# FP8 rounding in the last stage: half-width steps, a subtraction in two runs, and two graphs side by side

## The chip, the cores and the metric

The kernel runs on one core of a Trainium2 chip. Its engines are TensorE (PE in the profile, with weight loads apart as PEld), VectorE (DVE), ScalarE (ACT), GpSimd (POOL) and SyncE (SP, which issues the transfers here). The metric is the device time of one execution in microseconds, and lower is better.

## The reference

Four layers follow one another on x, of 32 graphs with 256 nodes and 256 features: an attention layer over an adjacency, an LSTM, three layers of graph attention with a feed-forward network, and the last stage, in which the change lies. That one is a matmul in an FP8 format, with one scale for all of x and one for the weight:

```python
x2d = _layernorm(x).reshape(-1, K)
x_scale = FP8_MAX / jnp.maximum(jnp.max(jnp.abs(x2d)), 1e-12)
x_fp8 = jnp.clip(x2d * x_scale, -FP8_MAX, FP8_MAX).astype(jnp.float8_e4m3fn)
...
res = jnp.matmul(x_fp8.astype(jnp.float32), w_fp8.astype(jnp.float32).T)
x = x + res * (1.0 / x_scale * (1.0 / w_scale))
```

## The kernel before

The last stage is `last_phase`. It holds all of x and its normalised form (`t.nodes`, in the tile `seq`) on the chip, and works on one graph at a time: 128 partitions by 2 x 256 numbers. The 32 graphs run as 16 pairs; of every tile there are two, picked by `i`, the graph's place in its pair.

The rounding to FP8 is arithmetic. VectorE scales and clips a value (`val`, L1801), takes its exponent by a bitwise operation (L1804), makes from that a large number, the step (`step_of`, L1807), whose last place is as wide as the FP8 spacing, and adds it to the value (`total`, L1811). The addition rounds. The step is taken off again by TensorE: `subtract` (L1779) multiplies each 128 x 128 block of `total` by the identity and the same block of `step_of` by minus the identity, and sums both in PSUM (`turn_bank`, the rows' `q_T`), which also transposes the block. ScalarE copies the result to bf16 (`xqT`, L1758). TensorE multiplies it by the rounded weight (`multiply`, L1788, `q_O`), ScalarE scales the product (`product`, L1763), GpSimd adds x (`res`, L1751), and SyncE stores `res`.

No planner is at work: each engine has a loop written out by hand and waits on semaphores. VectorE runs `quantise` for graph after graph. TensorE and ScalarE use `staggered`: the early part of a graph comes ahead of the late part of the graph before it. GpSimd and SyncE go in order. The semaphores that bound the buffers are `turned_ps` (PE has turned a graph, so its `total` and `step_of` may be written), `turned_done` and `out_ps` (PSUM banks and `xqT`), `product_done`, `res_done`, and `stored` (a `res` buffer has been stored).

Of the kernel before, what the change touches and what calls it, by code (L numbers as in the profile page):

```python
# [9 lines left out]
BF16 = mybir.dt.bfloat16  # L10
I32 = mybir.dt.int32
ALU = mybir.AluOpType
# [3 lines left out]
P = 128  # L16
B, N, D = 32, 256, 256
NT = N // P
KC = D // P
# [13 lines left out]
FP8_MAX = 448.0  # L33
# [1647 lines left out]
def last_phase(nc, t, a, out):  # L1681
# [4 lines left out]
    STEP = float(2 ** 20)  # L1686
    LEAST = 1.5 * 2 ** 14
    EXPONENT, HALF = 0x7F800000, 0x00400000
    U32 = mybir.dt.uint32
    with ExitStack() as ctx:  # L1690
        def sb(name, shape, dt=F32):
            return ctx.enter_context(nc.sbuf_tensor("q_" + name, shape, dt))
# [4 lines left out]
        weight = t.aw  # L1697
        wstep, wsum = (sb(n, [P, KC, D]) for n in ("wstep", "wsum"))
        wq = sb("wq", [P, KC, D], BF16)
        minus_ident, zero = sb("minus_ident", [P, P]), sb("zero", [P, 1])  # L1700
        most, tops = sb("most", [P, 2]), sb("tops", [P, 2])
        floor, inv, scale, rscale, oscale = (sb(n, [P, 2]) for n in ("floor", "inv", "scale", "rscale", "oscale"))
        val, step_of, total = ([sb(f"{n}{i}", [P, NT, D]) for i in range(2)] for n in ("val", "step", "total"))
        xqT = [sb(f"xqT{i}", [P, KC, N], BF16) for i in range(2)]
        product, res = ([sb(f"{n}{i}", [P, NT, D]) for i in range(2)] for n in ("product", "res"))
        turn_bank = [ctx.enter_context(nc.psum_tensor(f"q_T{i}", [P, 512], F32)) for i in range(2)]
# [10 lines left out]
        def staggered(eng, early, late):  # L1717

            early(0, 0)
            with eng.Fori(0, G - 1) as g:  # L1720
                early(g, 1)
                late(g, 0)
                early(g + 1, 0)
                late(g, 1)
            early(G - 1, 1)
            late(G - 1, 0)
            late(G - 1, 1)

        with nc.Block() as block:  # L1729

            @block.sync
            def _(sp):
                with sp.Fori(0, G) as g:
                    for i in range(2):
                        sp.wait_ge(res_done[i], g + 1)
                        sp.dma_start(out[g * 2 + i].rearrange("(t p) d -> p t d", p=P), res[i][:, :, :]).then_inc(stored[i], 16)
                for i in range(2):
                    sp.wait_ge(stored[i], G * 16)
# [31 lines left out]
            @block.tensor  # L1770
            def _(pe):
                def subtract(g, i):

                    pe.wait_ge(sum_done[i], g + 1)
                    pe.wait_ge(turned_done[i], g)
                    for c in range(KC):
                        for it in range(NT):
                            for k, (v, one) in enumerate(((total[i], t.ident), (step_of[i], minus_ident))):
                                last = pe.matmul(turn_bank[i][:, c * N + it * P:c * N + (it + 1) * P],  # L1779
                                                 v[:, it, c * P:(c + 1) * P], one[:, :], start=(k == 0), stop=(k == 1))  # L1780
                    last.then_inc(turned_ps[i], 1)

                def multiply(g, i):
                    pe.wait_ge(turned_done[i], g + 1)
                    pe.wait_ge(product_done[i], g)
                    for it in range(NT):
                        for c in range(KC):
                            last = pe.matmul(out_bank[i][:, it * D:(it + 1) * D], xqT[i][:, c, it * P:(it + 1) * P],  # L1788
                                             wq[:, c, :], start=(c == 0), stop=(c == KC - 1))
                    last.then_inc(out_ps[i], 1)  # L1790

                pe.wait_ge(ident_done, 1)
                pe.wait_ge(wq_done, 1)
                staggered(pe, subtract, multiply)

            @block.vector
            def _(dve):
                def quantise(g, i):
                    b = g * 2 + i
                    dve.wait_ge(turned_ps[i], g)  # L1800
                    dve.tensor_scalar(val[i][:, :, :], t.nodes[:, b, :, :], scale[:, 0:1], FP8_MAX, ALU.mult,  # L1801
                                      ALU.min).then_inc(val_done[i], 1)
                    dve.wait_ge(val_done[i], g + 1)  # L1803
                    dve.tensor_scalar(step_of[i][:, :, :].bitcast(U32), val[i][:, :, :].bitcast(U32), EXPONENT, HALF,  # L1804
                                      ALU.bitwise_and, ALU.bitwise_or).then_inc(power_done[i], 1)
                    dve.wait_ge(power_done[i], g + 1)
                    dve.tensor_scalar(step_of[i][:, :, :], step_of[i][:, :, :], STEP, LEAST, ALU.mult,  # L1807
                                      ALU.max).then_inc(step_done[i], 1)
                    dve.wait_ge(step_done[i], g + 1)

                    dve.scalar_tensor_tensor(out=total[i][:, :, :], in0=val[i][:, :, :], scalar=-FP8_MAX,  # L1811
                                             in1=step_of[i][:, :, :], op0=ALU.max, op1=ALU.add).then_inc(sum_done[i], 1)

                dve.tensor_reduce(most[:, 0:1], t.mosts[:, :], AX.X, ALU.max).then_inc(most_done, 1)
                dve.wait_ge(t.ffn_weight_in, 16)
                dve.tensor_reduce(most[:, 1:2], weight[:, :, :], AX.XY, ALU.max, apply_absolute_value=True).then_inc(most_done, 1)
                dve.tensor_scalar(minus_ident[:, :], t.ident[:, :], -1.0, None, ALU.mult).then_inc(ident_done, 1)

                dve.wait_ge(tops_done, 1)
                dve.tensor_scalar(floor[:, :], tops[:, :], 1e-12, None, ALU.max).then_inc(math_done, 1)  # L1820
                dve.wait_ge(math_done, 1)
                dve.reciprocal(inv[:, :], floor[:, :]).then_inc(math_done, 1)
                dve.wait_ge(math_done, 2)
                dve.tensor_scalar(scale[:, :], inv[:, :], FP8_MAX, None, ALU.mult).then_inc(math_done, 1)
                dve.wait_ge(math_done, 3)
                dve.reciprocal(rscale[:, :], scale[:, :]).then_inc(math_done, 1)
                dve.wait_ge(math_done, 4)
                dve.tensor_tensor(oscale[:, 0:1], rscale[:, 0:1], rscale[:, 1:2], ALU.mult).then_inc(math_done, 1)
                dve.wait_ge(math_done, 5)


                dve.tensor_scalar(weight[:, :, :], weight[:, :, :], scale[:, 1:2], FP8_MAX, ALU.mult, ALU.min).then_inc(wchain, 1)  # L1832
                dve.wait_ge(wchain, 1)
                dve.tensor_scalar(weight[:, :, :], weight[:, :, :], -FP8_MAX, None, ALU.max).then_inc(wchain, 1)
                dve.wait_ge(wchain, 2)
                dve.tensor_scalar(wstep[:, :, :].bitcast(U32), weight[:, :, :].bitcast(U32), EXPONENT, HALF,
                                  ALU.bitwise_and, ALU.bitwise_or).then_inc(wchain, 1)
                dve.wait_ge(wchain, 3)
                dve.tensor_scalar(wstep[:, :, :], wstep[:, :, :], STEP, LEAST, ALU.mult, ALU.max).then_inc(wchain, 1)
                dve.wait_ge(wchain, 4)  # L1840
                dve.tensor_tensor(wsum[:, :, :], weight[:, :, :], wstep[:, :, :], ALU.add).then_inc(wchain, 1)  # L1841
                dve.wait_ge(wchain, 5)
                dve.tensor_tensor(wq[:, :, :], wsum[:, :, :], wstep[:, :, :], ALU.subtract).then_inc(wq_done, 1)

                with dve.Fori(0, G) as g:  # L1845
                    for i in range(2):
                        quantise(g, i)


class Shared:  # L1850
# [3 lines left out]
def build_program(nc, a, out):  # L1854
# [4 lines left out]
    with ExitStack() as ctx:  # L1859
# [29 lines left out]
        t.ffn_weight_in = ctx.enter_context(nc.semaphore("ffn_weight_in"))  # L1889
        gnn_phase(nc, t, a, hidden, masks, aside)  # L1890
        last_phase(nc, t, a, out)


# [23 lines left out]
```

## Time and profile before

| What | us |
|---|---|
| median of 3 runs | 2969.48 |
| lowest and highest run | 2964.39, 2971.04 |
| the profiled execution's own time | 2961.34 |
| its span, first to last instruction | 2959.6 |
| the last stage in it, from about 2842 us on | about 118 |

The span is what the trace shows; the profiled execution's time has 1.7 us more around it. Times in rows count from the span's start. In the rows, tiles of this stage carry the prefix `q_`, and an L number is the line in the kernel before.

### The profile page before, as it was taken

To read this page: it belongs to the slowest core of one execution; us is meant where nothing else is said; L and a number is where in the kernel's file an instruction comes from. 1 tells how busy PE (TensorE), PEld (TensorE's weight loads), DVE (VectorE), ACT (ScalarE), POOL (GpSimd) and SP (SyncE) were. 2 spreads that over 40 slices of the span, in tenths; PEclk is the share of its full clock that TensorE was granted. 3 is DMA by queue.
4 is the path that set the end of the run, shared out by engine and by line. 5 is a ranking of instruction groups with operands and counts; after the bars stand their busy time and mean duration, and the time that the engine had idled before them with its cause. 6 is when DMAs were issued, how large, how long until landed. Compare 5 with 4: busy or idle time off the path is not lost. (4 is left out here: it accounts for less than half of the span.)

```text
span 2959.6 us, 117784 instructions
## 1 busy us (share of the span) xinstructions
PE 2674.2 (90%) x44608; PEld 2439.2 (82%) x44608; DVE 2071.1 (70%) x6141; ACT 1901.5 (64%) x5006; POOL 1612.1 (54%) x2677
## 2 busy tenths in 40 slices
PE   7999999978888888868888889999999999999957
PEld 5777777777777777758888888999999999999956
DVE  6887888744444444457777777777777788888868
ACT  4666666644444444447777777787787678888824
POOL 6777777600000000046666665666666678888844
PEclk9999999999999999979999999999999999999979
DMA  3111111000000000020000001100000000000002
GB/s 97 36 36 36 36 37 43 13 11 13 12 13 13 12 13 13 12 81 22 23 21 25 21 21 36 51 9 9 9 9 9 28 31 9 9 9 9 8 22 92
DMA packets 110837, 74.60 MB, mean 25 GB/s; under 512 B 51504, under 2 KB 109360, under 8 KB 110512
## 3 DMA queue, kind: packets, MB, share of 16 engines
q1 hardware_dynamic: 96800, 61.03, 7.1%
q10 hardware_dynamic: 13968, 12.72, 1.5%
q8 instruction: 35, 0.57, 0.1%
q14 instruction: 34, 0.28, 0.0%
HBM read 51.68 MB, written 22.02 MB: 25 GB/s over the span
## 5 line engine op out<-in xcount | busy, mean ns | idle before, releaser
L1613 PE MATMUL g_H<-g_hT_upper,g_w_upper 128*128 128x256 f32 x1536 | 465.9, 303 | 5.6 <-DVE g_hT_rest L1357 5.5
L1641 PE MATMUL g_F<-g_w_upper,g_act_upper 128*128 128x256 f32 x1408 | 406.4, 289 | 60.2 <-DVE g_act_rest L1390 60.2
L1613 PE MATMUL g_H<-g_hT_rest,g_w_upper 128*128 128x256 f32 x1536 | 437.1, 285 | 0.0
L1613 PE MATMUL g_H<-g_hT_upper,g_w_rest 128*128 128x256 f32 x1536 | 437.0, 284 | 0.0
L1189 ACT ACTIVATE g_act_raw<-g_H,g_small 128x256 f32<-128x256 f32 x768 | 319.0, 470 | 143.2 <-PE g_H L1613 142.0
L1641 PE MATMUL g_F<-g_w_upper,g_act_rest 128*128 128x256 f32 x1408 | 396.3, 281 | 0.0
L1641 PE MATMUL g_F<-g_w_rest,g_act_upper 128*128 128x256 f32 x1408 | 396.3, 281 | 0.0
L762 POOL COPY l_xt<-seq 128x64 f32 x256 | 60.5, 236 | 599.0 <-PE l_O L773 595.3
L1641 PEld LDWEIGHTS g_F<-g_w_upper,g_act_upper 128*128 128x128 f32 x1408 | 265.9, 189 | 71.5 <-DVE g_act_rest L1390 71.2
L330 ACT ACTIVATE a_probs<-a_S,a_nmax 128x256 f32<-128x256 f32 x512 | 236.3, 479 | 118.4 <-DVE a_nmax L424 85.3
L1613 PEld LDWEIGHTS g_H<-g_hT_upper,g_w_upper 128*128 128x128 f32 x1536 | 297.0, 193 | 13.4 <-issue 9.3
L1613 PEld LDWEIGHTS g_H<-g_hT_rest,g_w_upper 128*128 128x128 f32 x1536 | 297.2, 194 | 2.5
L1613 PEld LDWEIGHTS g_H<-g_hT_upper,g_w_rest 128*128 128x128 f32 x1536 | 296.5, 193 | 0.0
L801 ACT ACTIVATE l_ic<-l_G 128x128 f32<-128x128 f32 x256 | 71.1, 278 | 342.1 <-PE l_G L773 342.1
L1390 DVE TENSOR_TENSOR g_act_rest<-g_act_raw,g_act_upper 128x512 fp32r<-128x512 f32 x352 | 273.4, 777 | 6.8
L1641 PEld LDWEIGHTS g_F<-g_w_upper,g_act_rest 128*128 128x128 f32 x1408 | 265.9, 189 | 0.0
L1641 PEld LDWEIGHTS g_F<-g_w_rest,g_act_upper 128*128 128x128 f32 x1408 | 265.9, 189 | 0.0
L773 PE MATMUL l_G<-wh,l_hT 128*32 128x128 f32 x4096 | 165.4, 279 | 104.8 <-DVE l_hT L835 102.7
L820 DVE SCALAR_TENSOR_TENSOR l_fresh<-l_ic 128x64 f32<-128x64 f32 x256 | 57.7, 225 | 278.2 <-ACT l_ic L801 278.2
L1042 POOL TENSOR_TENSOR g_small<-g_small,eps_power 128x2 f32<-128x2 f32 x256 | 78.2, 306 | 296.3 <-DVE g_small L1350 169.1
L1045 POOL TENSOR_TENSOR g_small<-g_small,eps_power 128x2 f32<-128x2 f32 x256 | 220.5, 861 | 20.0
L773 PEld LDWEIGHTS l_G<-wh,l_hT 128*32 128x32 f32 x4096 | 96.7, 109 | 145.8 <-DVE l_hT L835 145.8
(224 smaller groups left out, 8410.7 us busy)
## 6 DMA issues: line engine op xcount, KB each, us to landing
gmask<-masks ACTq DMA_DIRECT2D x97, 128.0 KB, 2.0
x<-in_x_dram SPq DMA_DIRECT2D x32, 256.0 KB, 3.0
a_adj<-in_adj_dram SPq DMA_DIRECT2D x32, 256.0 KB, 2.7
hidden<-l_hs SPq DMA_DIRECT2D x512, 16.0 KB, 1.4
seq<-hidden SPq DMA_DIRECT2D x32, 256.0 KB, 2.7
out_dram<-q_res SPq DMA_DIRECT2D x32, 256.0 KB, 2.1
masks<-gmask SPq DMA_DIRECT2D x32, 128.0 KB, 1.7
g_w_raw<-in_L_gnn_W_dram SPq DMA_DIRECT2D x6, 512.0 KB, 3.9
```

The source lines that it names most:

```text
L330: last = act.activation(probs[h % PROBS][:, it, :], score_bank[h % HG][:, it * N:(it + 1) * N], ACT.Exp, bias=nmax[:, h, it:it + 1], accum ...
L762: pool.tensor_copy(xt[i][:, :, :], t.seq[:, :, s * 2 + i, :]).then_inc(xt_done, 1)
L773: last = pe.matmul(bank[j * B:(j + 1) * B, 0:(gates.stop - gates.start) * HQ], x[:, c, :], w[:, c, gates, j * HQ:(j + 1) * HQ], start=Fals ...
L801: act.activation(ic[:, :, :], ic_bank[u % 2][:, 0:2 * HQ], ACT.Tanh).then_inc(ic_done, 1)
L820: dve.scalar_tensor_tensor(out=fresh[:, :], in0=ic[:, 0, :], scalar=1.0, in1=ic[:, 1, :], op0=ALU.add, op1=ALU.mult)
L1042: pool.tensor_tensor(veps[:, :, 0], mv[:, :, 1], t.eps[:, :], ALU.add)
L1045: pool.tensor_tensor(rstd[:, :, 0], veps[:, :, 0], t.power[:, :], ALU.pow).then_inc(rstd_done, 1)
L1189: last = act.activation(act_raw[:, 2 * q + i, :], hidden_bank[q][:, i * N:(i + 1) * N], ACT.Gelu, bias=b1_shifted[:, 2 * q + i:2 * q + i + 1])
L1390: dve.tensor_tensor(act_rest[:, span, :], act_raw[:, span, :], act_upper[:, span, :].bitcast(F32), ALU.subtract).then_inc(act_done, 1)
L1613: last = pe.matmul(hidden_bank[m // 2][:, m % 2 * N:(m % 2 + 1) * N], w[:, c, m * P:(m + 1) * P], x[:, c, :], start=(c == 0 and k == 0), s ...
L1641: last = pe.matmul(ff_bank[:, it * D:(it + 1) * D], x[:, m, it * P:(it + 1) * P], w[:, m, :], start=(m == 0 and it == 0 and k == 0), stop= ...
```

## The change

The power is written to a tile of its own in bf16, taken from the upper half of each fp32 word of `val` (every second 16-bit number); the step is computed from it in bf16, and minus the identity is bf16 as well. `subtract` multiplies all four blocks of `total` first and then all four of `step_of`; only its first matmul starts the PSUM bank afresh. `quantise` takes both graphs of a pair: both values, both powers, both steps, both totals. The wait for `turned_ps` moves from the value to the step.

```diff
-        minus_ident, zero = sb("minus_ident", [P, P]), sb("zero", [P, 1])
+        minus_ident, zero = sb("minus_ident", [P, P], BF16), sb("zero", [P, 1])
...
-        val, step_of, total = ([sb(f"{n}{i}", [P, NT, D]) for i in range(2)] for n in ("val", "step", "total"))
+        val, total = ([sb(f"{n}{i}", [P, NT, D]) for i in range(2)] for n in ("val", "total"))
+        power_of, step_of = ([sb(f"{n}{i}", [P, NT, D], BF16) for i in range(2)] for n in ("power", "step"))
...
-                    for c in range(KC):
-                        for it in range(NT):
-                            for k, (v, one) in enumerate(((total[i], t.ident), (step_of[i], minus_ident))):
+                    for k, (v, one) in enumerate(((total[i], t.ident), (step_of[i], minus_ident))):
+                        for c in range(KC):
+                            for it in range(NT):
                                 last = pe.matmul(turn_bank[i][:, c * N + it * P:c * N + (it + 1) * P],
-                                                 v[:, it, c * P:(c + 1) * P], one[:, :], start=(k == 0), stop=(k == 1))
+                                                 v[:, it, c * P:(c + 1) * P], one[:, :], start=(k == 0 and c == 0 and it == 0), stop=(k == 1),
+                                                 skip_group_check=True)
...
-                def quantise(g, i):
-                    b = g * 2 + i
-                    dve.wait_ge(turned_ps[i], g)
-                    dve.tensor_scalar(val[i][:, :, :], t.nodes[:, b, :, :], scale[:, 0:1], FP8_MAX, ALU.mult,
-                                      ALU.min).then_inc(val_done[i], 1)
-                    dve.wait_ge(val_done[i], g + 1)
-                    dve.tensor_scalar(step_of[i][:, :, :].bitcast(U32), val[i][:, :, :].bitcast(U32), EXPONENT, HALF,
-                                      ALU.bitwise_and, ALU.bitwise_or).then_inc(power_done[i], 1)
-                    dve.wait_ge(power_done[i], g + 1)
-                    dve.tensor_scalar(step_of[i][:, :, :], step_of[i][:, :, :], STEP, LEAST, ALU.mult,
-                                      ALU.max).then_inc(step_done[i], 1)
-                    dve.wait_ge(step_done[i], g + 1)
-
-                    dve.scalar_tensor_tensor(out=total[i][:, :, :], in0=val[i][:, :, :], scalar=-FP8_MAX,
-                                             in1=step_of[i][:, :, :], op0=ALU.max, op1=ALU.add).then_inc(sum_done[i], 1)
+                def quantise(g):
+
+                    for i in range(2):
+                        dve.wait_ge(sum_done[i], g)
+                        dve.tensor_scalar(val[i][:, :, :], t.nodes[:, g * 2 + i, :, :], scale[:, 0:1], FP8_MAX, ALU.mult,
+                                          ALU.min).then_inc(val_done[i], 1)
+                    for i in range(2):
+                        dve.wait_ge(val_done[i], g + 1)
+                        upper_half = val[i][:, :, :].bitcast(U16).rearrange("p t (d h) -> p t d h", h=2)[:, :, :, 1]
+                        dve.tensor_scalar(power_of[i][:, :, :].bitcast(U16), upper_half, EXPONENT >> 16, HALF >> 16,
+                                          ALU.bitwise_and, ALU.bitwise_or).then_inc(power_done[i], 1)
+                    for i in range(2):
+                        dve.wait_ge(power_done[i], g + 1)
+                        dve.wait_ge(turned_ps[i], g)
+                        dve.tensor_scalar(step_of[i][:, :, :], power_of[i][:, :, :], STEP, LEAST, ALU.mult,
+                                          ALU.max).then_inc(step_done[i], 1)
+                    for i in range(2):
+                        dve.wait_ge(step_done[i], g + 1)
+
+                        dve.scalar_tensor_tensor(out=total[i][:, :, :], in0=val[i][:, :, :], scalar=-FP8_MAX,
+                                                 in1=step_of[i][:, :, :], op0=ALU.max, op1=ALU.add).then_inc(sum_done[i], 1)
```

In program order, VectorE's loop over the pairs held these rows before (`q_step` is written twice, first with the power and then with the step):

```order
L1801 TENSOR_SCALAR q_val<-seq,q_scale 128x512
L1803 REGISTER_ALU
L1804 TENSOR_SCALAR q_step<-q_val 128x512
L1807 TENSOR_SCALAR q_step<-q_step 128x512
L1811 SCALAR_TENSOR_TENSOR q_total<-q_val,q_step 128x512
L1801 ISA
L1801 TENSOR_SCALAR q_val<-seq,q_scale 128x512
L1804 TENSOR_SCALAR q_step<-q_val 128x512
L1807 TENSOR_SCALAR q_step<-q_step 128x512
L1811 SCALAR_TENSOR_TENSOR q_total<-q_val,q_step 128x512
```

The same loop in the changed kernel, whose lines are numbered anew; "x2" is one op for each graph of the pair:

```order
L1804 TENSOR_SCALAR q_val<-seq,q_scale 128x512
L1804 ISA
L1804 TENSOR_SCALAR q_val<-seq,q_scale 128x512
L1807 REGISTER_ALU
L1809 TENSOR_SCALAR q_power<-q_val 128x512 x2
L1814 TENSOR_SCALAR q_step<-q_power 128x512 x2
L1819 SCALAR_TENSOR_TENSOR q_total<-q_val,q_step 128x512 x2
```

The second graph's value has moved ahead of the first graph's power, and both steps ahead of both totals. On TensorE, one graph's turn in the loop, with the product of the graph before it, was:

```order
L1779 MATMUL q_T<-ident,q_total 128x128
L1779 MATMUL q_T<-q_minus_ident,q_step 128x128
L1779 MATMUL q_T<-ident,q_total 128x128
L1779 MATMUL q_T<-q_minus_ident,q_step 128x128
L1779 MATMUL q_T<-ident,q_total 128x128
L1779 MATMUL q_T<-q_minus_ident,q_step 128x128
L1779 MATMUL q_T<-ident,q_total 128x128
L1779 MATMUL q_T<-q_minus_ident,q_step 128x128
L1788 MATMUL q_O<-q_wq,q_xqT 128x256 x4
```

And in the changed kernel, two turns of the loop on TensorE:

```order
L1780 MATMUL q_T<-ident,q_total 128x128 x4
L1780 MATMUL q_T<-q_minus_ident,q_step 128x128 x4
L1790 MATMUL q_O<-q_wq,q_xqT 128x256 x4
L1775 REGISTER_ALU
L1780 MATMUL q_T<-ident,q_total 128x128 x4
L1780 MATMUL q_T<-q_minus_ident,q_step 128x128 x4
L1790 MATMUL q_O<-q_wq,q_xqT 128x256 x4
```

The matmuls of a graph are as many as before, and stand in two runs of four; the place of the product between two graphs is the same.

## Rows read from the trace of the kernel before

**Rows 1.** The page: its first line, and the chain that ended last by line.
```profile
span 2959.6 us, 117784 instructions
...
DVE q_step L1807 1%; PE q_T L1779 1%; DVE q_val L1801 0%; DVE q_step L1804 0%; DVE q_total L1811 0%; PE q_O L1788 0%; POOLq L1729 0%; POOL q_res L1751 0%; ACT q_product L1763 0%; ACT q_xqT L1758 0%; DVEq L1845 0%; DVEq L1801 0%; DVE q_wsum L1841 0%; DVE aw L1832 0%; DVEq L1803 0%
```

**Rows 2.** Groups by line, 2842 to 2960 us: busy us, mean ns, idle before.
```profile
L1751 POOL TENSOR_TENSOR q_res<-q_product,x 128x512 f32<-128x512 f32 x32 | 43.7, 1370 | 64.3 <-ACT q_product L1763 37.7 <-issue 21.4 <-DMA out_dram<-q_res 5.2
...
L1807 DVE TENSOR_SCALAR q_step<-q_step 128x512 f32<-128x512 f32 x32 | 33.0, 1032 | 1.1
...
L1801 DVE TENSOR_SCALAR q_val<-seq,q_scale 128x512 f32 x32 | 18.8, 587 | 5.6 <-PE q_T L1779 5.3
L1804 DVE TENSOR_SCALAR q_step<-q_val 128x512 uint32<-128x512 uint32 x32 | 16.5, 516 | 1.1
...
L1817 DVE TENSOR_SCALAR q_minus_ident<-ident 128x128 f32<-128x128 f32 x1 | 0.2, 217 | 0.0
```

**Rows 3.** Windows: length, busy PE, PEld, DVE, ACT, POOL, granted clock, DMA share, GB/s.
```profile
2886.00:2892.00 6.00, 4.13 (x34) 3.82 (x35) 5.76 (x10) 1.91 (x3) 2.56 (x2) 1.00 0.29 102
...
2904.00:2950.00 46.00, 38.14 (x309) 33.18 (x307) 44.41 (x62) 19.29 (x31) 20.46 (x16) 1.00 0.24 86
```

**Rows 4.** Timeline of the steady part: start us, duration us, engine, line, operation.
```profile
2919.74 0.69 DVE L1811 SCALAR_TENSOR_TENSOR q_total<-q_val,q_step 128x512 f32<-128x512 f32 x1
...
2920.35 0.48 DVE L1801 TENSOR_SCALAR q_val<-seq,q_scale 128x512 f32 x1
...
2920.49 0.49 PE L1779 MATMUL q_T<-ident,q_total 128*128 128x128 f32 x2 [0.54 <-DVE q_total L1811]
...
2920.87 0.43 DVE L1804 TENSOR_SCALAR q_step<-q_val 128x512 uint32<-128x512 uint32 x1
...
2921.00 1.43 POOL L1751 TENSOR_TENSOR q_res<-q_product,x 128x512 f32<-128x512 f32 x1 [1.57 <-ACT q_product L1763]
...
2921.33 1.37 DVE L1807 TENSOR_SCALAR q_step<-q_step 128x512 f32<-128x512 f32 x1
...
2922.38 0.60 PE L1788 MATMUL q_O<-q_wq,q_xqT 128*128 128x256 bf16 x4
...
2922.74 0.69 DVE L1811 SCALAR_TENSOR_TENSOR q_total<-q_val,q_step 128x512 f32<-128x512 f32 x1
...
2923.35 0.48 DVE L1801 TENSOR_SCALAR q_val<-seq,q_scale 128x512 f32 x1
```

**Rows 5.** Single lines: ns least/median/most, first and last start us.
```profile
L1804 DVE TENSOR_SCALAR q_step<-q_val x32: 426/427/1378, 2853.6 to 2948.0; 128x512 uint32<-128x512 uint32 x32
L1811 DVE SCALAR_TENSOR_TENSOR q_total<-q_val,q_step x32: 691/692/694, 2854.5 to 2949.9; 128x512 f32<-128x512 f32 x32
...
L1390 DVE TENSOR_TENSOR g_act_rest<-g_act_raw,g_act_upper x352: 658/692/1243, 1309.1 to 2824.6; 128x512 fp32r<-128x512 f32 x176
...
L1357 DVE TENSOR_TENSOR g_hT_rest<-g_A,g_hT_upper x96: 656/690/693, 1295.5 to 2813.8; 128x512 fp32r<-128x512 f32 x96
```

**Rows 6.** Timeline of the stage's start.
```profile
2855.49 0.77 PE L1779 MATMUL q_T<-ident,q_total 128*128 128x128 f32 x2 [27.67 <-DVE q_total L1811]
...
2862.37 0.77 ACT L1763 ACTIVATE q_product<-q_O,q_zero,q_oscale 128x512 f32<-128x512 f32 x1
...
2870.12 0.69 DVE L1811 SCALAR_TENSOR_TENSOR q_total<-q_val,q_step 128x512 f32<-128x512 f32 x1
...
2870.90 1.32 DVE L1801 TENSOR_SCALAR q_val<-seq,q_scale 128x512 f32 x1
```

**Rows 7.** Timeline of POOL alone.
```profile
2870.25 3.09 POOL L1751 TENSOR_TENSOR q_res<-q_product,x 128x512 f32<-128x512 f32 x2 [21.41 <-issue]
2874.79 2.49 POOL L1751 TENSOR_TENSOR q_res<-q_product,x 128x512 f32<-128x512 f32 x2 [1.46 <-DMA out_dram<-q_res]
...
2886.98 1.38 POOL L1751 TENSOR_TENSOR q_res<-q_product,x 128x512 f32<-128x512 f32 x1 [1.21 <-DMA out_dram<-q_res]
...
2954.33 2.48 POOL L1751 TENSOR_TENSOR q_res<-q_product,x 128x512 f32<-128x512 f32 x2 [1.93 <-ACT q_product L1763]
```

More of the change, by code:

```diff
@@ L1688, in last_phase @@
     EXPONENT, HALF = 0x7F800000, 0x00400000
-    U32 = mybir.dt.uint32
+    U32, U16 = mybir.dt.uint32, mybir.dt.uint16
     with ExitStack() as ctx:
@@ L1845, in _ @@
                 with dve.Fori(0, G) as g:
-                    for i in range(2):
-                        quantise(g, i)
+                    quantise(g)
 class Shared:
```

## The prediction

> **What bounds the kernel now.** I began with the page: a span of 2959.6 us, and a chain that ended last whose leading lines are all in the last stage, on the vector engine (DVE) and then TensorE (PE) [rows 1]. The stage takes some 118 us; nothing else is touched by the change, so only these 118 us can move.
>
> Next I cut the stage into windows. From 2904 to 2950 DVE is busy 44.4 of 46 us, PE 38.1, POOL 20.5, at full granted clock [rows 3]. So DVE paces the stage. A busy PE tells less: the timeline shows its first `q_T` matmul of a graph starting right after that graph's `q_total` ends.
>
> The groups by line say what is odd: `q_step` L1807 costs 1032 ns on average and L1804 516, for ops whose undisturbed time is near 427 [rows 2, 5]. The timeline explains it [rows 4]. POOL's add (L1751) starts at 2921.00, while L1804 runs; the next DVE op, L1807 at 2921.33, takes 1.37 us in place of 0.43. So POOL's add and DVE's op exclude one another, and POOL has its turn between two DVE ops. It goes the other way too: at 2870.12 `q_total` is running, POOL's first add, issued at 2870.25, is one of two that take 3.09 us together, and the next `q_val` is stretched to 1.32 us [rows 6, 7]. `q_total` reads two SBUF tensors, and is itself never longer than 694 ns, since POOL never came in ahead of it; but `g_act_rest` L1390, which also has two SBUF inputs, goes from 658 to 1243, while L1357, with one input in PSUM, stays within 656 to 693 [rows 5].
>
> One graph then is, start to start: `q_total` to `q_val` 0.61, `q_val` to L1804 0.52, L1804 to L1807 0.46, and L1807 without the hold 0.46: 2.05 us of DVE's own, and 0.95 of hold; 3.00 together, as the totals at 2919.74 and 2922.74 show [rows 4].
>
> The account closes over the whole stretch. The seventh `q_total` ends at 2870.12 + 0.69 = 2870.8 and the last at 2949.9 + 0.69 = 2950.6 [rows 5, 6]: 79.8 us for 25 graphs. 25 x 2.05 = 51.3; the other 28.5 us belong to the POOL adds that start in between. These are 29 of 32, since the last two start at 2954.33 [rows 7] and the one before them about 3 us earlier: 0.98 us of hold each. DVE idles for next to nothing net. The price of this stage after POOL's start is therefore (graphs left) x (DVE's own time) + 29 holds.
>
> **The change, part by part.** *Taking two graphs together.* In the rows a DVE op that needs the result of the op before it starts 0.03 us after that one's end (L1804 to L1807: 0.46 for 0.43), and one that does not starts 0.08 before it (`q_total` to `q_val`: 0.61 for 0.69) [rows 4]. In the new order each op follows one on the other graph, so all four get the second spacing: `q_val` 0.40, power 0.35, `q_total` 0.61. Bounds: nothing gained (0.11 to 0.12 for each of three ops lost again), or all of it. I take all, since the row has the same op with a fulfilled wait ahead of it.
>
> *Power from the upper half-words.* No row has a 16-bit op that reads every second half-word. Below: 0.43, as L1804, the same operation over the same 512 places; above: 0.69, as `q_total`, which handles its 512 places at the slow rate [rows 4, 5]. I take 0.43, the nearest row, and that it still excludes POOL as L1807 does. The Trainium skill, "Vector Engine (DVE) Microarchitecture Reference", section 5.1, asks a step of one element only of the packed modes, not of the mode that uses both ports at two elements per cycle; by that rule too the op would take 0.43 and keep excluding POOL, and the sum is the same. No run shows it yet.
>
> *Step in bf16.* `q_minus_ident` with 128 fp32 elements takes 217 ns [rows 2] and 512 take 427 [rows 5], so 147 ns are fixed and 280 are streaming. Bounds: 0.15 (no streaming left) and 0.43 (as now). I take streaming halved with the bytes, 0.29, spaced at 0.21.
>
> DVE's own time is then 0.40 + 0.35 + 0.21 + 0.61 = 1.57 us per graph, for 2.05. The 0.48 are the closer spacing of three ops (0.11 to 0.12 each) and the narrower step (0.14).
>
> *Holds.* POOL's add is not touched. Every DVE op of the stage still excludes it, so each of the 29 holds still costs 0.98.
>
> *Subtraction in two runs.* An fp32 matmul shows as two records; a graph's 16 records take 2920.49 to 2922.38, 0.118 each [rows 4]. The totals keep 8 records, the steps become 4 bf16 ones. Bounds for one: half a record's pace and a whole one, 0.06 to 0.12. So 1.2 to 1.4 us for 1.9. PE is not the pace, so this is worth nothing in the steady part by itself; it matters for the new wait. Both `q_total` now come after both steps, and the second step waits for the graph two back to be turned. From one first total to the next PE needs 1.3 + 0.6 (`q_O`, [rows 4]) + 1.3, and DVE then step and total, 0.21 + 0.69: 4.1 us a pair. DVE itself needs 2 x 1.57 + 2 x 0.98 = 5.1. The wait has 1.0 us of cover; if a hold fell on its far side as well as the near one, it would cost up to that.
>
> *Start.* The first total comes 0.48 later (four ops of the other graph lie ahead of it). Then two subtractions run with PE still at half its later pace: the first took from 2855.49 to about 2859.3 [rows 6], 0.24 a record; now 8 x 0.24 + 4 x 0.12 to 0.24, about 2.5 in place of 3.8. The second had gained from the clock's rise and gains less. Net I take the first product, now at 2862.37, as 0.9 us earlier, and with it POOL's first add: 2869.35 for 2870.25 (the delay of 7 us between them is POOL's own and stays). While POOL loads, the ring of buffers fills: PE stops behind the fifth graph's products, which wait for ScalarE, which waits for POOL. DVE gets through 8 totals by 2869.5; before, 7 by 2870.8.
>
> *Idle after that.* With everything ahead of POOL full, DVE waits for PE to turn the graphs again, and PE has stood still for 4 us. I find 0.5 us of DVE idle net of holds if PE's clock stays up, 3 if it falls as after the first start; I take 2.
>
> *Sum.* 2869.5 + 24 x 1.57 (37.7) + 29 x 0.98 (28.4) + 2.0 = 2937.6 for the last total's end, against 2950.6: 13.0 us earlier. Behind it, the last two totals now end 0.6 apart and PE has two subtractions to do there; each is shorter, and I get 0.3 us more until POOL's last add. So 12.7 us: a span of 2946.9, and 2961.34 - 12.7 = 2948.6 for the profiled execution. That execution is 8.1 us below the median of the runs, 2969.48; on the median's scale the forecast is 2956.8.
>
> **The rivals.** *POOL and the store become the pace.* From 2870.25 to 2886.98 POOL does eight adds back to back in 16.7 us, 4.18 a pair, with waits for the stores of the two `q_res` buffers [rows 7]. It cannot go faster: #31 at 2869.35 + 15 x 4.18 = 2932.1, and the end 5.3 later (2959.6 - 2954.33): 2937.4, 22 us earlier, 2947.3 on the median's scale. For it speaks that 5.1 is close to 4.18. It takes place if the power op runs at 0.69 and leaves POOL free, so that holds are hidden under two such ops in a row (1.22 us a pair). The Trainium skill, "SBUF — State Buffer", section "Who interferes with whom", says that an op with one SBUF input outside the two-port modes does not contend with GpSimd. The rows agree for L1357. Against it: the nearest row of the op itself, L1804.
>
> *Half the gain.* The power op takes 0.69 and holds are not hidden: 24 x 0.26 = 6.2 us less. Or the step stays at 0.43: 3.4 less. Or the closer spacing fails: 24 x 0.34 = 8.2 less. That leaves 4 to 9 us, 2960 to 2965.
>
> *Slower: PE's clock.* PE will be busy about 3.6 of 5.1 us, where it is 38.1 of 46 now, and in one piece, so that a gap of some 1.5 us opens in each pair. If the clock fell to 1.2 GHz in such gaps, a subtraction takes 2.5 and `q_O` 0.9: 5.9 from first total to second turn, and with step, total and one hold 7.8 a pair against 6.0 now. Over 12 pairs that is +21 us at worst, 2990; it decides when over 0.4 of the pairs run so. Against it: from 2886 to 2892 PE is busy 4.13 of 6 us with such a gap, and the granted clock is 1.00 [rows 3].
>
> *No change.* Both holds of a pair fall behind the wait for the second turn: 3.2 + 0.9 + 1.96 = 6.1 a pair, for 6.0 now; only the 1 or 2 us of the start are left. Against it: products reach POOL about 2 us apart, and that stretch is 0.9 long without holds.
>
> **How the numbers follow.** Likeliest, 0.58: 9 to 17 us earlier, 2952 to 2961, forecast 2956.8. POOL's pace 0.13. Half the gain 0.17. No change 0.06, slower 0.06. A difference under 0.2% (5.9 us) is about what a measurement of this kernel cannot tell from none: faster is 0.58 + 0.13 + 0.10 of the halves, 0.81; same 0.12; slower 0.07. The range runs from POOL's pace to the poorer halves, 2947 to 2966.
>
> **What would show it.** Right: `q_val` at 0.48, power at 0.43, `q_step` at 0.29 where no hold falls, starts 0.08 ahead of the end before; pairs of totals every 5.1 us; one stretched op of DVE, by about 0.95, for each POOL add; PE at full clock, waiting for totals. Wrong: power ops near 0.69 with POOL's adds beside them; pairs of totals every 4.2 with POOL waiting for stores; DVE waiting for `q_T` in each pair; granted clock below 1.0 in the steady part. What would make the forecast wrong is above all a different number or length of holds, since 28 of the 68 us after POOL's start are theirs.

## The result, and the profile after

| | median us | runs |
|---|---|---|
| before | 2964.12 | 20 (2960.57 to 2971.04) |
| changed | 2954.47 | 20 (2947.98 to 2960.89) |

The ratio is 0.9967, with a 95% interval of 0.996 to 0.9973: 8 to 12 us faster. The forecast took 12.7 us, 3.1 more than the medians differ by, off a median of three runs that lay 5.4 us above that of twenty. The two errors partly cancel: that the time forecast, 2956.8, lies only 2.3 us from the measured one is in part luck.

The spans of the two profiled executions differ by less, 2955.9 and 2959.6, and that is no measure of the change. The code ahead of the last stage is the same, yet the stage's first `q_val` starts at 2853.1 in one and at 2860.4 in the other; over the profiles of this study it starts anywhere from 2851.7 to 2862.8. So I measure the stage by itself, from its first `q_val` to the end of the span: 106.5 us before and 95.5 after, 11.0 less.

The groups by line of the changed kernel's last stage (busy us, mean ns, idle before and its releaser) answer to [rows 2]:

```profile
L1752 POOL TENSOR_TENSOR q_res<-q_product,x 128x512 f32<-128x512 f32 x32 | 46.7, 1459 | 50.4 <-ACT q_product L1764 24.5 <-issue 20.6 <-DMA out_dram<-q_res 5.1
...
L1819 DVE SCALAR_TENSOR_TENSOR q_total<-q_val,q_step 128x512 f32<-128x512 f32 x32 | 34.5, 1117 | 0.0
...
L1814 DVE TENSOR_SCALAR q_step<-q_power 128x512 bf16<-128x512 bf16 x32 | 19.8, 648 | 8.0 <-PE q_T L1780 8.0
...
L1804 DVE TENSOR_SCALAR q_val<-seq,q_scale 128x512 f32 x32 | 16.0, 539 | 0.0
...
L1809 DVE TENSOR_SCALAR q_power<-q_val 128x512 uint16<-128x512 uint16 x32 | 13.1, 449 | 0.0
```

The hold (what POOL's add costs the VectorE op beside it) has moved: it was on L1807 and now falls on `q_total` and `q_step`. What the ops take alone is in the least and median of their lines (ns, then first and last start):

```profile
L1809 DVE TENSOR_SCALAR q_power<-q_val x32: 412/415/1484, 2861.2 to 2942.7; 128x512 uint16<-128x512 uint16 x32
...
L1814 DVE TENSOR_SCALAR q_step<-q_power x32: 279/290/1358, 2861.9 to 2943.2; 128x512 bf16<-128x512 bf16 x32
L1819 DVE SCALAR_TENSOR_TENSOR q_total<-q_val,q_step x32: 678/684/1758, 2862.3 to 2945.1; 128x512 f32<-128x512 f32 x32
```

Power 415 and step 290 ns are the two values taken from bounds. `q_total` now does reach 1758, which it never did before [rows 5]: POOL's add now comes in ahead of it.

The timeline of the steady part, all engines, answers to [rows 4] ("x2" is both graphs of the pair, one behind the other):

```profile
2895.92 1.34 POOL L1752 TENSOR_TENSOR q_res<-q_product,x 128x512 f32<-128x512 f32 x1 [1.80 <-ACT q_product L1764]
2896.06 1.56 DVE L1814 TENSOR_SCALAR q_step<-q_power 128x512 bf16<-128x512 bf16 x2
...
2897.54 2.36 DVE L1819 SCALAR_TENSOR_TENSOR q_total<-q_val,q_step 128x512 f32<-128x512 f32 x2
2897.75 1.59 POOL L1752 TENSOR_TENSOR q_res<-q_product,x 128x512 f32<-128x512 f32 x1 [0.50 <-ACT q_product L1764]
...
2898.27 1.16 PE L1780 MATMUL q_T<-ident,q_total 128*128 128x128 f32 x8 [1.73 <-DVE q_total L1819]
...
2899.27 0.39 PE L1780 MATMUL q_T<-q_minus_ident,q_step 128*128 128x128 bf16 x4
...
2899.49 0.60 PE L1790 MATMUL q_O<-q_wq,q_xqT 128*128 128x256 bf16 x4
...
2899.82 0.87 DVE L1804 TENSOR_SCALAR q_val<-seq,q_scale 128x512 f32 x2
...
2900.61 0.75 DVE L1809 TENSOR_SCALAR q_power<-q_val 128x512 uint16<-128x512 uint16 x2
...
2901.28 1.55 DVE L1814 TENSOR_SCALAR q_step<-q_power 128x512 bf16<-128x512 bf16 x2
...
2902.76 2.35 DVE L1819 SCALAR_TENSOR_TENSOR q_total<-q_val,q_step 128x512 f32<-128x512 f32 x2
```

From one pair of totals to the next it is 2902.76 - 2897.54 = 5.22 us, where two graphs took 6.03 before. VectorE never stops: 0.87, 0.75, then the steps with one hold (1.55, where two steps alone take 0.48) and the totals with another (2.36 for 1.28). TensorE's subtraction takes 2898.27 to 2899.49, 1.22 us for 1.9. Its eight records of `q_total` take 1.00 of that, no less than eight records took before (0.118 each), and the steps 0.22: the saving lies in the bf16 step.

By windows (length, busy PE, PEld, DVE, ACT, POOL, granted clock, DMA share, GB/s) answering to [rows 3]:

```profile
2860.00:2876.00 16.00, 11.66 (x88) 10.57 (x88) 11.64 (x30) 3.84 (x6) 0.00 (x0) 0.74 0.00 0
2876.00:2892.00 16.00, 9.99 (x68) 8.71 (x68) 12.39 (x16) 8.45 (x13) 11.23 (x8) 0.79 0.32 115
2892.00:2945.00 53.00, 34.95 (x320) 30.07 (x320) 53.00 (x83) 25.35 (x40) 30.34 (x21) 1.00 0.28 99
```

In the steady window DVE is busy 53.0 of 53 us and PE 35.0 at the full clock. The 0.74 and 0.79 of the two windows ahead of it mix two levels: the granted clock is 0.50 until about 2868 and again from 2880 to 2884, after PE had stood still for 3.5 us around POOL's first add (2876.76). VectorE's timeline there has its only waits for PE:

```profile
2865.79 0.29 DVE L1814 TENSOR_SCALAR q_step<-q_power 128x512 bf16<-128x512 bf16 x1 [0.77 <-PE q_T L1780]
2868.03 0.29 DVE L1814 TENSOR_SCALAR q_step<-q_power 128x512 bf16<-128x512 bf16 x1 [1.95 <-PE q_T L1780]
...
2872.02 0.29 DVE L1814 TENSOR_SCALAR q_step<-q_power 128x512 bf16<-128x512 bf16 x1 [0.83 <-PE q_T L1780]
2872.23 1.29 DVE L1819 SCALAR_TENSOR_TENSOR q_total<-q_val,q_step 128x512 f32<-128x512 f32 x2
...
2876.02 0.29 DVE L1814 TENSOR_SCALAR q_step<-q_power 128x512 bf16<-128x512 bf16 x1 [0.83 <-PE q_T L1780]
2876.23 2.35 DVE L1819 SCALAR_TENSOR_TENSOR q_total<-q_val,q_step 128x512 f32<-128x512 f32 x2
...
2882.72 0.97 DVE L1814 TENSOR_SCALAR q_step<-q_power 128x512 bf16<-128x512 bf16 x1 [1.67 <-PE q_T L1780]
2885.61 0.54 DVE L1814 TENSOR_SCALAR q_step<-q_power 128x512 bf16<-128x512 bf16 x1 [1.92 <-PE q_T L1780]
```

Just ahead of POOL's first add the pairs come 4.00 us apart (2872.23, 2876.23), paced by PE's turn; behind it there are two waits of 1.7 and 1.9, and then none.

### The profile page after: what moved, and what is told of

Same layout as the page of the kernel before. It is cut to its first block and busy times, and to the rows that moved or that the text cites. A ratio compares the mean times of both kernels' runs of the same rounds, so it can differ in the third digit from the quotient of the medians.

```text
span 2955.9 us, 117560 instructions
## 1 busy us (share of the span) xinstructions
PE 2657.7 (90%) x44480; PEld 2422.1 (82%) x44480; DVE 2065.2 (70%) x6141; ACT 1903.6 (64%) x5006; POOL 1619.1 (55%) x2677
```

## The experiments

The theory was: once POOL adds, the stage is VectorE's own time plus one hold for each POOL add. The rivals were that the narrower ops alone make the gain, that PE's shorter subtraction is worth nothing, and that the 7 us ahead of POOL's first add lie on the path. The stage is always first `q_val` to end of span, from one profile each; ratios are against the kernel before.

**One graph at a time** undoes the pairing and keeps the rest; `quantise(g, i)` does the value, power, step and total of one graph:

```diff
...
-                    quantise(g)
+                    for i in range(2):
+                        quantise(g, i)
```

> The changed kernel with one part undone: VectorE takes one graph after the other again; half-word power, bf16 step and the subtraction in two runs stay. The stage is measured from the first q_val to the end of the span: 106.5 us before, 95.5 changed. Theory (VectorE's own time plus one hold for each POOL add): each op follows one that it needs, so value 0.52, power 0.46, step 0.32, total 0.61 = 1.91 a graph in place of 1.57, and a hold of about 1.0: totals every 2.9 us, 5.8 a pair for 5.2; the stage 102 to 104. Rival (the narrower ops and the shorter subtraction make the gain, the pairing nothing): pairs at 5.2, stage 95 to 96.

Measured: stage 99.8 us, ratio 0.9973 (0.9961 to 0.9985). Its timeline on VectorE, and POOL's add in it:

```profile
2911.55 0.69 DVE L1813 SCALAR_TENSOR_TENSOR q_total<-q_val,q_step 128x512 f32<-128x512 f32 x1
2912.16 0.48 DVE L1802 TENSOR_SCALAR q_val<-seq,q_scale 128x512 f32 x1
2912.68 1.37 DVE L1806 TENSOR_SCALAR q_power<-q_val 128x512 uint16<-128x512 uint16 x1
2914.08 0.29 DVE L1810 TENSOR_SCALAR q_step<-q_power 128x512 bf16<-128x512 bf16 x1
2914.41 0.69 DVE L1813 SCALAR_TENSOR_TENSOR q_total<-q_val,q_step 128x512 f32<-128x512 f32 x1
```
```profile
2912.31 1.46 POOL L1752 TENSOR_TENSOR q_res<-q_product,x 128x512 f32<-128x512 f32 x1 [1.40 <-ACT q_product L1764]
```

Totals come every 2.86 us (2911.55, 2914.41), 5.72 a pair: own time 0.52 + 0.46 + 0.32 + 0.61 = 1.91 and a hold of 0.95. The pace was expected, and the rival falls. The stage was expected longer, by 2 to 4 us: I had added 24 x 0.34 to the changed kernel's, but the hold here is 0.95 and not the 1.07 of the pairs (29 x 0.12 = 3.5 back). The runs also settle the half-word op: it takes 0.43 alone here, and the row shows it held to 1.37 beside POOL's add. The Trainium skill ("Vector Engine (DVE) Microarchitecture Reference", section 5.1) asks a step of one element of the packed modes and not of the two-port mode, so the op could keep the pace of two elements per cycle; the trace agrees, at 415 ns in the changed kernel for the 427 of the fp32 op.

**The pairing alone** puts fp32 power and step and the old subtraction back; of its edits, the one of the power:

```diff
...
-                        dve.tensor_scalar(power_of[i][:, :, :].bitcast(U16), upper_half, EXPONENT >> 16, HALF >> 16,
+                        dve.tensor_scalar(power_of[i][:, :, :].bitcast(U32), val[i][:, :, :].bitcast(U32), EXPONENT, HALF,
```

> The pairing alone: power and step in fp32, the subtraction as before (16 records, 1.9 us), but VectorE takes two graphs together with the wait ahead of the steps. Theory: VectorE's own time is 2 x (0.40 + 0.35 + 0.35 + 0.61) = 3.42 a pair, with two holds 5.5; but from one first total to the next the second turn needs 1.9 + 0.45 + 1.9, then step and total 1.0 = 5.3, and a hold behind the wait makes it 6.3: VectorE waits for q_T in every pair, pairs at 5.6 to 6.3, stage 100 to 110, so most of the gain is gone. Rival (TensorE's shorter subtraction is worth nothing): pairs at 5.5, no wait for q_T in the steady part, stage 98 to 99.

Measured: stage 105.1 us, ratio 0.9991 (0.9982 to 1.0001), no difference that can be told. VectorE's timeline, and its row of the waits in the stage (us in total, times, longest):

```profile
2921.50 0.70 DVE L1812 TENSOR_SCALAR q_step<-q_power 128x512 f32<-128x512 f32 x1 [1.03 <-PE q_T L1780]
2922.12 1.28 DVE L1817 SCALAR_TENSOR_TENSOR q_total<-q_val,q_step 128x512 f32<-128x512 f32 x2
...
2927.24 0.70 DVE L1812 TENSOR_SCALAR q_step<-q_power 128x512 f32<-128x512 f32 x1 [1.03 <-PE q_T L1780]
2927.86 1.28 DVE L1817 SCALAR_TENSOR_TENSOR q_total<-q_val,q_step 128x512 f32<-128x512 f32 x2
```
```profile
DVE q_step L1812 <- PE q_T L1780: 19.5, 17, 2.0
```

Pairs at 5.74, with a wait of 1.03 for PE in each: the wait that the change adds binds as soon as the subtraction is long. One of the pair's two POOL adds runs mostly within that wait (the step behind it takes 0.70 us, and the pair's other step 0.41), so that wait and holds do not simply add. So the two halves of the change, which save 0.3 us a pair each by themselves (6.03 to 5.72 and 5.74), save 0.81 together.

**POOL's add loaded early** gives POOL one small add ahead of the loop:

```diff
...
+                pool.wait_ge(zero_done, 1)
+                pool.tensor_tensor(spare[:, :], zero[:, :], zero[:, :], ALU.add)
```

> The changed kernel, with one add of a 128x1 tile on POOL right after the all-reduce, so that whatever POOL does in the 7 us ahead of its first add is over before the first product. Theory (own time plus holds): the work on VectorE stays the same, 32 x 1.57 + 29 x 1.07 = 81.3 to the last total, and only its idle time at the start can go: about 1 us of it is left, stage 91 to 93 for 95.5. Rival A (the 7 us lie on the path): stage 88 to 89. Rival B (the steady pace takes it all back): 95 to 96.

Measured: stage 91.5 us, ratio 0.9947 (0.9932 to 0.9963). POOL's timeline:

```profile
2854.51 0.38 POOL L1749 TENSOR_TENSOR q_spare<-q_zero 128x1 f32<-128x1 f32 x1 [7.09 <-issue]
2860.08 1.55 POOL L1755 TENSOR_TENSOR q_res<-q_product,x 128x512 f32<-128x512 f32 x1 [5.19 <-ACT q_product L1767]
```

The 7 us now pass ahead of the small add, and POOL waits for the first product. The pace stays 5.22, and the stage gives 4.0 of the 7 us, as the theory had it: only VectorE's idle time could go.

**The add on VectorE** takes the holds away. VectorE scales and adds in one op, for the pair before; POOL's adds and ScalarE's scaling are gone, and TensorE subtracts both graphs and then multiplies both:

```diff
...
+                def finish(g, i):
+                    dve.wait_ge(out_ps[i], g + 1)
+                    dve.wait_ge(stored[i], g * 16)
+                    dve.scalar_tensor_tensor(out=res[i][:, :, :], in0=out_bank[i][:, :].rearrange("p (t d) -> p t d", t=NT),
+                                             scalar=oscale[:, 0:1], in1=t.x[:, g * 2 + i, :, :], op0=ALU.mult,
+                                             op1=ALU.add).then_inc(res_done[i], 1)
...
-                with dve.Fori(0, G) as g:
-                    quantise(g)
+                quantise(0)
+                with dve.Fori(0, G - 1) as g:
+                    quantise(g + 1)
+                    for i in range(2):
+                        finish(g, i)
```

> Holds taken away: VectorE scales the product and adds x in one op that reads PSUM and one SBUF tensor, for the pair before, behind the totals; POOL's adds and ScalarE's scaling are gone, TensorE subtracts both graphs and then multiplies both. Theory: VectorE's own time 1.57 + 0.61 = 2.18 a graph, no hold, pairs at 4.4 for 5.2; no 7 us for POOL at the start, one engine less at the end: stage 79 to 82, some 15 us shorter than the changed kernel. Rival (another bound lies close under 5.2: TensorE's turn, the stores, or a granted clock that falls): pairs at 5 or more, stage 90 or more.

Measured: stage 77.7 us, ratio 0.992 (0.9907 to 0.9934). The timeline on VectorE:

```profile
2892.31 1.28 DVE L1810 SCALAR_TENSOR_TENSOR q_total<-q_val,q_step 128x512 f32<-128x512 f32 x2
...
2893.51 1.40 DVE L1816 SCALAR_TENSOR_TENSOR q_res<-q_O,q_oscale,x 128x512 f32<-128x512 f32 x2
...
2896.70 1.28 DVE L1810 SCALAR_TENSOR_TENSOR q_total<-q_val,q_step 128x512 f32<-128x512 f32 x2
```

Pairs at 4.39 (expected 4.4), no total above its own time (684 ns at most), and a stage a little below the range. One more op a graph on the pacing engine costs 0.66 us (4.39 for the 3.07 of a pair without holds) and takes away 1.07. The stage also loses POOL's 7 us at the start and one engine at the end, so the pace and not the stage is what shows the holds.

**Half of POOL's add** asks what the hold is made of; ScalarE writes the other half of the output, without x, by an op of its own:

```diff
...
-                        pool.tensor_tensor(res[i][:, :, :], product[i][:, :, :], t.x[:, g * 2 + i, :, :], ALU.add)
+                        pool.tensor_tensor(res[i][:, 0:1, :], product[i][:, 0:1, :], t.x[:, g * 2 + i, 0:1, :], ALU.add)
```

> The changed kernel with POOL's add on the first half of each graph only (128x256 in place of 128x512); the other half of the output is the scaled product without x. Question: of what is the hold made, 1.07 us an add in the changed kernel, 0.95 to 0.98 in the kernel before and with one graph at a time? Theory A: POOL's own time on the tiles, which goes with its elements, and 0.11 for the start 0.08 ahead of the end that the held op loses. An add of half the size takes about 0.72 for 1.26, so the hold falls from 1.07 to 0.53 and a pair from 5.22 to 4.1, or up to 4.5, since TensorE's turn needs 4.0 a pair. Theory B: a fixed price of taking turns: the hold stays near 1.07, pairs at 5.1 to 5.2.

Measured, one profile: stage 89.9 us. The timeline:

```profile
2901.84 1.81 DVE L1822 SCALAR_TENSOR_TENSOR q_total<-q_val,q_step 128x512 f32<-128x512 f32 x2
...
2902.29 0.81 POOL L1752 TENSOR_TENSOR q_res<-q_product,x 128x256 f32<-128x256 f32 x1 [0.52 <-ACT q_product L1767]
...
2905.47 0.73 POOL L1752 TENSOR_TENSOR q_res<-q_product,x 128x256 f32<-128x256 f32 x1 [2.37 <-DMA out_dram<-q_res]
...
2905.61 0.73 DVE L1817 TENSOR_SCALAR q_step<-q_power 128x512 bf16<-128x512 bf16 x1 [0.30 <-PE q_T L1783]
...
2906.26 1.82 DVE L1822 SCALAR_TENSOR_TENSOR q_total<-q_val,q_step 128x512 f32<-128x512 f32 x2
```

The two totals take 1.81 in place of 2.36, so the hold is 0.53 for 1.07: it is 0.54 shorter, beside a POOL op that is 0.53 shorter (0.73 undisturbed, for 1.26). So, over the two sizes run, the hold goes with POOL's own time, and is no fixed price. Pairs come at 4.42, with a wait for PE; ScalarE and POOL also wait for stores here, since the edit moved a wait.

**The value on ScalarE**, on top of the add on VectorE, is the version that the account points to:

```diff
...
+                def value(g, i):
+                    act.wait_ge(sum_done[i], g)
+                    act.activation(val[i][:, :, :], t.nodes[:, g * 2 + i, :, :], ACT.Identity, bias=zero[:, :],
+                                   scale=scale[:, 0:1]).then_inc(val_done[i], 1)
...
+                with act.Fori(0, G - 1) as g:
+                    for i in range(2):
+                        value(g + 1, i)
+                    for i in range(2):
+                        evict(g, i)
```

> Add on VectorE as in e4, and the value's scaling moved to ScalarE (without the upper clip, which only takes off what rounding left above 448). Theory: VectorE's own time falls by 0.40 a graph to 1.78, 3.5 a pair; TensorE needs 2 x (1.22 + 0.45) and short waits, 3.6 to 3.7, and becomes the pace: pairs at 3.7 to 3.9 for 4.39, stage 68 to 71 for 77.7. Rival (stores of 256 KB or ScalarE's order set the pace): pairs at 4.2 or more, stage 75 or more.

Measured: ratio 0.99 (0.9885 to 0.9915), the fastest of all, 2934.64 us. Its first `q_val` no longer waits for the weight's rounding; from it the stage is 71.0 us, and from the same place in VectorE's chain as the others (4.24 us behind the start of `q_floor`) 67.8. The timeline:

```profile
2893.67 1.29 DVE L1819 SCALAR_TENSOR_TENSOR q_total<-q_val,q_step 128x512 f32<-128x512 f32 x2
...
2894.50 1.52 ACT L1756 ACTIVATE q_val<-seq,q_zero,q_scale 128x512 f32 x2 [0.51 <-DVE q_total L1819]
...
2894.61 1.13 PE L1780 MATMUL q_T<-ident,q_total 128*128 128x128 f32 x8
2894.88 1.41 DVE L1825 SCALAR_TENSOR_TENSOR q_res<-q_O,q_oscale,x 128x512 f32<-128x512 f32 x2
...
2897.45 1.29 DVE L1819 SCALAR_TENSOR_TENSOR q_total<-q_val,q_step 128x512 f32<-128x512 f32 x2
```

Pairs at 3.78, within 3.7 to 3.9. From 2880 to 2918 TensorE is busy 35.5 and VectorE 37.0 of 38 us; in each pair TensorE's products wait 0.25 us for `xqT`, and its weight loads 0.2 for `q_total`. So the pace came as expected, but that TensorE alone sets it, as the theory had it, is not shown.

## Why the prediction was right, and where it was off

The mechanism held: VectorE's own time plus a hold for each POOL add. The forecast gain of 12.7 us was too large by 1.7 against the stage's 11.0, and lies just outside what the runs allow (8 to 12).

- *VectorE's own time*: forecast 1.57 a graph. Without holds the first pair takes 3.07, 1.535 a graph (2860.40 to 2863.47). Power at 0.43 and step at 0.29, both chosen from bounds, came as chosen, and so did the closer spacing. 24 x 0.035 = 0.8 us better than forecast.
- *Holds*: this term was mis-sized. Forecast 29 x 0.98; a hold takes 1.07 (2.36 - 1.28, 1.55 - 0.48), and 29 of them are 2.6 us more. 29 adds do start in this stretch; 26 of them hold an op in full, and three fall wholly or in part into waits for PE, which the idle time below is net of. With one graph at a time the hold is 0.95 again, for the same POOL add. The difference, 0.11 to 0.12, is the spacing that pairing gained: an op that starts 0.08 ahead of the end before it cannot do so when POOL's add comes between. Counted from the end of the op before, a held op ends about 1.0 us beyond its own time either way: 0.03 + 0.95 with one graph at a time, 1.07 - 0.08 in pairs. That fits all three kernels, but no run takes it apart further. I had credited the closer spacing to every op and overlooked that two ops of a pair lose it.
- *The start*: POOL's first add was forecast 16.2 us behind the first `q_val`, and came at 16.4. Eight totals belong ahead of it, as forecast, but the eighth ends, without its hold, 0.7 later than forecast: the last pair was paced by PE at 4.00.
- *Idle time*: 2 us taken. From the eighth total's end without its hold (2877.5) to the last one's (2946.85) there are 69.3 us; 24 x 1.535 and 29 x 1.07 are 67.9; 1.5 remain. PE's clock did fall there, and for that case the prediction had worked out 3, without a fall 0.5; that the 2 between them came near is luck.
- *The end*: 9.05 us from the last total to the span's end, for 9.0 before; 9.3 had been forecast.

Together, in us by which the stage came out longer than forecast: 0.7 - 0.8 + 2.6 - 0.5 - 0.3 = 1.7.

Of the rivals, POOL and the stores did not become the pace: POOL waits for stores six times, five of them by 2893 and once at the very end. The slower clock did not come: the granted clock is 1.00 in the steady window, with a gap of 1.7 us in each pair. "Both holds behind the wait" does not occur: VectorE waits for PE six times, all by 2886. "Half the gain" needed an op that came otherwise than taken, and none did. That the wait for the second turn has little cover was real, and the pairing alone shows its price.

## What to carry to other kernels

Where two engines exclude one another, as here, the pace is the pacing engine's own time and the other's turns together, and the account (own time of the pacing engine plus so many turns of the other) can be closed on the trace before anything is changed. Interleaving independent work gains the overlap at each op's start, but not at the ops between which the other engine takes its turn. And the largest gain may be to take the other engine's op over: here 0.66 us on VectorE for 1.07 of hold.

## What the runs showed of the hardware that I had not expected

- POOL's 7 us ahead of its first add were there at both sizes run: 7.1 us from the first product's end to the add of 128x512 in the kernel before (2863.14 to 2870.25), and 7.09 us of idle time before one of 128x1. Ahead of the loop the latter passed while VectorE worked, and POOL then waited 5.19 us for the first product.
- A two-input op whose tensors both lie in SBUF goes from 0.68 to 1.76 us when POOL's add comes first. That such an op contends with GpSimd's reads is stated by the Trainium skill, "SBUF — State Buffer", section "Who interferes with whom", and the trace agrees. An op of the variants that reads PSUM and one SBUF tensor had no POOL op beside it, but the kernel before has such an op in L1357 [rows 5]: 89 of its 96 overlap a POOL op in time, and none takes more than 693 ns.
